# Attention with all 40 score tiles split: more low halves on GpSimd, nine high halves by transfers

## What was changed

All 40 tiles are split. GpSimd makes 12 low halves a head instead of 8. Nine tiles a head ("moved") get their high half from a transfer that GpSimd issues, from `pt` (float32) to `pt_h` (float32r), which rounds on the way; ScalarE then takes one exponential of such a tile, and its score buffer is free after that one. VectorE makes the low half of a moved tile six slots after its exponential, and of other tiles one slot after (before: two for all). The weighting by V lies 8 slots behind (before 6); there are 8 `pt`, 10 `pt_h` and 8 `pt_l` buffers (before 10, 9 and 9).

```diff
--- before.py
+++ after.py
@@ -551,9 +551,13 @@
 
 
 
-    LAG = 6
-    RAW = 10
-    RING = 9
+    LAG = 8
+    SOON = 1
+    LATE = 6
+    MOVES = 9
+    RAW = 8
+    RING = 10
+    LOWS = 8
     HALVES = 2
 
     def __init__(self):
@@ -579,9 +583,12 @@
         self.items = [(int(t), x) for t, x in sorted(timed, key=lambda y: y[0])]
         assert max(t for t, _ in self.items) < n
 
-        self.split = [i not in (4, 14, 24, 34) for i in range(n)]
-        assert sum(self.split) % self.RING == 0
-        self.low = [None if not x else "P" if i in (1, 6, 11, 17, 21, 26, 30, 37) else "D" for i, x in enumerate(self.split)]
+        self.split = [True] * n
+        assert sum(self.split) % self.RING == 0 and sum(self.split) % self.LOWS == 0
+        self.low = [None if not x else "P" if i in (3, 5, 9, 12, 16, 20, 23, 25, 32, 33, 37, 39) else "D" for i, x in enumerate(self.split)]
+        self.moved = [i in (6, 7, 10, 13, 19, 22, 24, 29, 31) for i in range(n)]
+        assert sum(self.moved) % self.MOVES == 0 and all(self.split[i] and self.low[i] == "D" for i, x in enumerate(self.moved) if x)
+        self.low = ["M" if x else self.low[i] for i, x in enumerate(self.moved)]
 
     def pieces(self, u):
 
@@ -592,14 +599,14 @@
 
         return P * (QG * self.groups[x[1]] + x[2] + 1)
 
-    def ring(self, s):
-
-        return sum(self.split[:s]) % self.RING
-
-    def ring_before(self, h, s):
+    def ring(self, s, size=RING):
+
+        return sum(self.split[:s]) % size
+
+    def ring_before(self, h, s, size=RING):
 
         order = [i for i, x in enumerate(self.split) if x]
-        at = order.index(s) - self.RING
+        at = order.index(s) - size
         return (h, order[at]) if at >= 0 else (h - 1, order[at])
 
     def present(self, h):
@@ -650,7 +657,8 @@
     plan = HeadPlan()
     N = len(plan.slots)
     NI = len(plan.items)
-    NS = sum(plan.split)
+    NA = sum(plan.split) - sum(plan.moved)
+    NM = sum(plan.moved) // plan.MOVES
     assert NI % 2 == 0 and N % plan.RAW == 0 and N % 2 == 0 and NG % 2 == 0 and len(plan.ahead) % 2 == 0
     BF16 = mybir.dt.bfloat16
     ROWS = 3 * HD
@@ -673,7 +681,7 @@
         turned = [sb(f"turned{b}", [2 * HQ, P]) for b in range(2)]
         pt = [sb(f"pt{k}", [P, HALF]) for k in range(plan.RAW)]
         pt_h = [sb(f"pt_h{k}", [P, HALF], F32R) for k in range(plan.RING)]
-        pt_l = [sb(f"pt_l{k}", [P, HALF], F32R) for k in range(plan.RING)]
+        pt_l = [sb(f"pt_l{k}", [P, HALF], F32R) for k in range(plan.LOWS)]
         ot = [sb(f"ot{k}", [VS, HALF]) for k in range(2)]
         share = sb("share", [P, QG])
         osum = sb("osum", [P, QG, HD])
@@ -697,8 +705,10 @@
         st_done = sem("st_done")
         exp_done = sem("exp_done")
         high_made = sem("high_made")
+        high_moved = [sem(f"high_moved{j}") for j in range(plan.MOVES)]
         low_p = sem("low_p")
         low_d = sem("low_d")
+        low_m = sem("low_m")
         pv_done = sem("pv_done")
         ot_copied = sem("ot_copied")
         o_made = sem("o_made")
@@ -716,15 +726,19 @@
                 body(h, h % 3)
 
         def high_ready(eng, h, s):
-            after(eng, high_made, NS * h + sum(plan.split[:s + 1]))
+            if plan.moved[s]:
+                m = sum(plan.moved[:s])
+                after(eng, high_moved[m % plan.MOVES], (h * NM + m // plan.MOVES) * 16 + 16)
+            else:
+                after(eng, high_made, NA * h + sum(plan.split[:s + 1]) - sum(plan.moved[:s + 1]))
 
         def low_ready(eng, h, s):
-            eng_low = {"P": low_p, "D": low_d}[plan.low[s]]
+            eng_low = {"P": low_p, "D": low_d, "M": low_m}[plan.low[s]]
             after(eng, eng_low, plan.low.count(plan.low[s]) * h + plan.low[:s + 1].count(plan.low[s]))
 
         def scores_read(eng, h, s):
 
-            if plan.split[s]:
+            if plan.split[s] and not plan.moved[s]:
                 high_ready(eng, h, s)
             else:
                 after(eng, exp_done, N * h + s + 1)
@@ -785,17 +799,34 @@
                                          pattern=[[1, P]], channel_multiplier=-1))
             pool.sem_inc(tables_made, 1)
 
+            passed = nc.alloc_semaphore("passed_pool")
+
+            def low(h, s):
+                _, g, k = plan.slots[s]
+                c = masked_columns(g, k)
+                r = plan.ring(s)
+                high_ready(pool, h, s)
+                before = plan.ring_before(h, s, plan.LOWS)
+                after(pool, pv_done, N * before[0] + before[1] + 1)
+                pool.tensor_tensor(pt_l[plan.ring(s, plan.LOWS)][:, c:], pt[s % plan.RAW][:, c:], wide(pt_h[r][:, c:]),
+                                   ALU.subtract).then_inc(low_p, 1)
+
+            def move_high(h, s):
+
+                _, g, k = plan.slots[s]
+                c = masked_columns(g, k)
+                before = plan.ring_before(h, s)
+                after_plainly(pool, passed, pv_done, N * before[0] + before[1] + 1)
+                after_plainly(pool, passed, exp_done, N * h + s + 1)
+                pool.dma_start(pt_h[plan.ring(s)][:, c:], pt[s % plan.RAW][:, c:]
+                               ).then_inc(high_moved[sum(plan.moved[:s]) % plan.MOVES], 16)
+
             def period(h, _):
                 for s in range(N):
-                    if plan.low[s] != "P":
-                        continue
-                    _, g, k = plan.slots[s]
-                    c = masked_columns(g, k)
-                    r = plan.ring(s)
-                    high_ready(pool, h, s)
-                    before = plan.ring_before(h, s)
-                    after(pool, pv_done, N * before[0] + before[1] + 1)
-                    pool.tensor_tensor(pt_l[r][:, c:], pt[s % plan.RAW][:, c:], wide(pt_h[r][:, c:]), ALU.subtract).then_inc(low_p, 1)
+                    if plan.moved[s]:
+                        move_high(h, s)
+                    elif plan.low[s] == "P":
+                        low(h, s)
             heads(pool, period)
 
         @block.vector
@@ -861,15 +892,15 @@
 
             def low(h, s):
 
-                if not exists(h) or plan.low[s] != "D":
+                if not exists(h) or plan.low[s] not in ("D", "M"):
                     return
                 _, g, k = plan.slots[s]
                 c = masked_columns(g, k)
                 r = plan.ring(s)
-                before = plan.ring_before(h, s)
+                before = plan.ring_before(h, s, plan.LOWS)
                 high_ready(dve, h, s)
                 after(dve, pv_done, N * before[0] + before[1] + 1)
-                dve.tensor_tensor(pt_l[r][:, c:], pt[s % plan.RAW][:, c:], wide(pt_h[r][:, c:]), ALU.subtract).then_inc(low_d, 1)
+                dve.tensor_tensor(pt_l[plan.ring(s, plan.LOWS)][:, c:], pt[s % plan.RAW][:, c:], wide(pt_h[r][:, c:]), ALU.subtract).then_inc({"D": low_d, "M": low_m}[plan.low[s]], 1)
 
             first = plan.period(-1)
             for _, x, n, d in first:
@@ -890,7 +921,10 @@
                     for half in range(2):
                         if more and plan.last_piece[half] + 1 == s:
                             w_high(h + 1, half)
-                    low(*back(h, s, 2, N))
+                    for by in (plan.LATE, plan.SOON):
+                        at = back(h, s, by, N)
+                        if plan.moved[at[1]] == (by == plan.LATE):
+                            low(*at)
                     for t, x, n, d in items:
                         if t == s and x[0] == "output":
                             share_out(h - x[2], x, d)
@@ -900,8 +934,10 @@
                         if more and plan.last_piece[half] + 1 == s:
                             w_low(h + 1, half)
             heads(dve, period)
-            for s in range(N - 2, N):
-                low(H - 1, s)
+            for s in range(N, N + plan.LATE):
+                for by in (plan.LATE, plan.SOON):
+                    if s - by < N and plan.moved[s - by] == (by == plan.LATE):
+                        low(H - 1, s - by)
             for i, (x, n, d) in enumerate(tail(plan)):
                 dve.wait_ge(o_made, NG * (H - 1) + x[1])
                 output(x, n, d, plan.buffer(H - 1, len(plan.present(H - 1)) + i))
@@ -1044,7 +1080,7 @@
                     high_ready(pe, h, s)
                     pe.matmul(p_o[u % 2][0:VS, c:], vs[b][:, k, 0:VS], pt_h[r][:, c:], start=first, stop=False)
                     low_ready(pe, h, s)
-                    last = pe.matmul(p_o[u % 2][0:VS, c:], vs[b][:, k, 0:VS], pt_l[r][:, c:], start=False, stop=final)
+                    last = pe.matmul(p_o[u % 2][0:VS, c:], vs[b][:, k, 0:VS], pt_l[plan.ring(s, plan.LOWS)][:, c:], start=False, stop=final)
                 else:
                     after(pe, exp_done, N * h + s + 1)
                     last = pe.matmul(p_o[u % 2][0:1 + HD, c:], wide(vs[b][:, k, VS:VC]), pt[s % plan.RAW][:, c:], start=False, stop=final)
```

## The program it belongs to

```python
scores = einsum('bqhd,bkhd->bhqk', q, k) * (1 / 32)
scores = where(causal, scores + slopes * rel, -inf)
attn = softmax(scores, axis=-1)
out = einsum('bhqk,bkhd->bqhd', attn, v)
h = h + (out @ w_proj + b_proj)
```

## The kernel as it stood

| | |
|---|---|
| time, median of 3 runs | 2711.47 us (2707.97 to 2712.0) |
| the profiled execution's own time | 2712.7 us |
| its span in the profile | 2710.9 us |
| PE / DVE / ACT / POOL busy over the span | 92% / 66% / 50% / 18% |
| `pt` exponential (ScalarE) | x1280, 545 ns mean |
| `pt_h` exponential (ScalarE) | x1152, 550 ns mean |
| `pt_l` subtraction on VectorE | x896, 703 ns mean |
| `pt_l` subtraction on GpSimd | x256, 1182 ns mean |
| mean granted TensorE clock | 0.964 of full speed |

### Its profile

How to read it: one execution, slowest core, us unless ns; L and a number is a source line. 1 busy time by engine, 2 the same in 40 slices (tenths; PEclk the granted TensorE clock), 3 DMA queues, 4 the chain that set the end, 5 groups by cost and what they waited for, 6 DMA issues and landing times. The chain is left out here.

```text
span 2710.9 us, 42747 instructions
## 1 busy us (share of the span) xinstructions
PE 2486.7 (92%) x11776; PEld 1702.7 (63%) x11776; DVE 1801.2 (66%) x3106; ACT 1351.4 (50%) x2944; POOL 476.5 (18%) x433
## 2 busy tenths in 40 slices
PE   7699999999589999999999999999999989998999
PEld 5577777777455555555555555555555547876887
DVE  6722222222289989898989898989898964435544
ACT  2211111111058777787778787878787871102010
POOL 5300000000012122222212221212222223211211
PEclk9999999999779999999999999999999999998999
DMA  5534433433523131212222221213131112112000
GB/s 169 152 126 133 133 118 124 132 126 102 134 51 73 37 73 36 66 43 62 47 52 57 47 62 42 67 37 72 37 72 37 37 39 79 46 40 94 39 31 39
DMA packets 70151, 200.60 MB, mean 74 GB/s; under 512 B 10460, under 2 KB 27868, under 8 KB 63708
## 3 DMA queue, kind: packets, MB, share of 16 engines
q1 hardware_dynamic: 62952, 174.90, 22.9%
q0 software_dynamic: 7040, 24.12, 3.2%
HBM read 122.15 MB, written 76.32 MB: 73 GB/s over the span
## 5 line engine op out<-in xcount | busy, mean ns | idle before, releaser
L922 ACT ACTIVATE pt<-p_t 128x512 f32<-128x512 f32 (+3 forms) x1280 | 696.5, 545 | 300.5 <-PE p_t L1028 165.1
L812 DVE TENSOR_REDUCE top<-p_s 128x1 f32<-128x1024 f32 (+7 forms) x768 | 685.9, 904 | 127.0 <-PE p_s L978 88.3
L927 ACT ACTIVATE pt_h<-p_t 128x512 fp32r<-128x512 f32 (+3 forms) x1152 | 633.9, 550 | 0.0
L872 DVE TENSOR_TENSOR pt_l<-pt,pt_h 128x512 fp32r<-128x512 f32 (+3 forms) x896 | 614.6, 703 | 18.8 <-ACT pt_h L927 12.2
L1025 PE MATMUL p_t<-qs,ks 100*128 100x512 f32 (+3 forms) x1280 | 522.1, 409 | 19.4 <-ACT pt_h L927 15.9
L798 POOL TENSOR_TENSOR pt_l<-pt,pt_h 128x512 fp32r<-128x512 f32 (+2 forms) x256 | 302.7, 1182 | 1196.5 <-ACT pt_h L927 1026.0
L978 PE MATMUL p_s<-ks,qs 100*128 100x512 f32 (+3 forms) x1280 | 421.3, 399 | 72.8 <-DVE top L812 47.3
L1045 PE MATMUL p_o<-pt_h,vs 128*65 128x512 f32 (+3 forms) x1152 | 448.1, 389 | 0.0
L1025 PEld LDWEIGHTS p_t<-qs,ks 100*128 100x128 f32 x1280 | 244.0, 191 | 288.3 <-ACT pt_h L927 199.7
L1047 PE MATMUL p_o<-pt_l,vs 128*65 128x512 f32 (+3 forms) x1152 | 422.1, 367 | 0.0
L99 PE MATMUL p_y<-xh,wq_h 128*128 128x512 f32 x768 | 306.3, 399 | 28.3 <-DVE y L511 18.6
(11 more groups left out here) (158 smaller groups left out, 2999.7 us busy)
## 6 DMA issues: line engine op xcount, KB each, us to landing
v_scratch<-v_out SPq DMA_DIRECT2D x32, 784.0 KB, 3.6
vs<-v_scratch SPq DMA_DIRECT2D x32, 784.0 KB
qs<-qh_scratch SPq DMA_DIRECT2D x64, 256.0 KB
ks<-kh_scratch SPq DMA_DIRECT2D x64, 256.0 KB
wq_raw<-in_w_qkv POOLq DMA_DIRECT2D x24, 512.0 KB, 4.2
h_scratch<-w_row SPq DMA_DIRECT2D x16, 512.0 KB, 4.6
qh_scratch<-y_h SPq DMA_DIRECT2D x32, 256.0 KB, 2.8
ql_scratch<-y_l SPq DMA_DIRECT2D x32, 256.0 KB, 3.3
```

What stands on the lines that cost most here:

```text
L812: dve.tensor_reduce(top[:, t, c // CHUNK:c // CHUNK + 1], p_s[buf][:, 0:width], AX_X, ALU.max).then_inc(item_used, 1)
L872: dve.tensor_tensor(pt_l[r][:, c:], pt[s % plan.RAW][:, c:], wide(pt_h[r][:, c:]), ALU.subtract).then_inc(low_d, 1)
L922: act.activation(pt[s % plan.RAW][:, c:], p_t[s % 2][:, c:], ACT.Exp).then_inc(exp_done, 1)
L927: act.activation(pt_h[r][:, c:], p_t[s % 2][:, c:], ACT.Exp).then_inc(high_made, 1)
```

## Forecast, written ahead of the run

The prediction took TensorE and VectorE together to bound the attention stage (93% and 90% busy). Its terms, -0.7 -0.5 +0.8 = -0.4 us a head, times 32, gave -13 us, so 2698 us, range 2655 to 2755.

## On the chip

Run time went up by 2.1%.

The changed kernel takes 2766.01 us (median of 4 runs, 2762.8 to 2774.23) against 2711.27 us (median of 4): 2.1% slower, ratio 1.0209 [1.0185, 1.0233]. The forecast was 2698 us, with a range to 2755.

A forecast was written before the change was run, and what follows sets the result against it.

The forecast's parts named there:

- the term for the transfers: Attention stage: nine GpSimd-issued transfers have 5.7 to 6.9 us, against 4.2 us landing for 512 KB; mostly in time.
- The strongest way to the other side: Transfers land late behind GpSimd's own subtractions, in-order VectorE stalls: 1.5 us a head more, 2746 us; chance of slower 0.38.
- VectorE's cost from GpSimd: Four more GpSimd subtractions cost VectorE about 1.5 us a head; half its idle time absorbed, 0.8 us reaches TensorE.
- The gain of the whole change: Attention heads: 0.4 us less a head, times 32, 13 us less, so 2698 us; chance of faster 0.49.
- The term for the four tiles that are now split: TensorE's weighting: four unsplit tiles a head go, saving 0.45 us a head, about 0.7 us with part of sequencer's gap.
- The relief of ScalarE: ScalarE loses nine high halves, gains four, some 3 us a head, mostly off the path: up to 0.5 us saved.

## Looking back

### Why the prediction was wrong

**The measured outcome and its cause.** The change made the kernel 55 us slower, 2711.3 to 2766.0 us, where 2698 us was forecast. The main cause is shown: three of the nine rounding transfers a head (slots 7, 10 and 13) fall into the loads of queries, keys and values for a later head, and land in 5.0 to 11.7 us instead of 2.3; a fourth (slot 6) joins them in one head of four. VectorE takes its work in order, so it stood before the low half of such a tile (87 us between 1000 and 2100 us), TensorE stood before the weighting (42.5 us for the transfer, 17.8 us for VectorE's low half), and ScalarE stood 156.3 us for a `pt` buffer that VectorE had still to read. With the loads cut to a sixteenth of their columns and all else in place, no engine waited for a transfer and the kernel took 2680.0 us: 86 us are this meeting of transfers and loads. (ScalarE still stood 121.6 us.) With the loads left whole and the tiles of slots 6, 7, 10 and 13 exchanged for those of slots 0, 1, 2 and 28, it took 2678.5 us. With slots 6, 7, 10 and 13 as the only moved tiles it took 142 us more than with no transfers at all (2823.9 against 2681.9 us).

**More than half of these 86 us came through the clock.** Between 1000 and 2100 us a head took 47.7 us with the change (923 score tiles, 40 a head) and 45.1 us with small loads (975). TensorE's idle time a head is 5.4 us against 4.3 us, its busy time 42.3 against 40.9, for the same 210 matmuls, at a granted clock of 0.93 against 0.97. So of 2.5 us a head 1.1 us are longer waits, and 1.4 us are matmuls that run slower. Cut into windows of 2 us, the windows at full clock show no slower matmuls with the change (159 ns of busy time for each, 162 ns with small loads). The added busy time lies in stretches of lower clock: 34 of them with the change, 18 with small loads. One stall in the timeline of the kernel after, and then the windows of 2 us around it (TensorE's busy time and matmuls first, the granted clock third from the end):

```profile
1590.16 0.45 PE L1083 MATMUL p_o<-pt_l,vs 128*65 128x512 f32 x1 [0.87 <-DVE pt_l L903]
...
1592.73 0.69 PE L1081 MATMUL p_o<-pt_h,vs 128*65 128x512 f32 x1 [1.47 <-DMA pt_h<-pt]
```

```profile
1588.00:1590.00 2.00, 1.29 (x7) 0.66 (x6) 2.00 (x2) 0.51 (x2) 1.71 (x2) 1.00 1.06 211
1590.00:1592.00 2.00, 1.10 (x5) 0.59 (x5) 0.71 (x2) 0.66 (x2) 0.06 (x1) 1.00 1.08 205
1592.00:1594.00 2.00, 1.14 (x2) 0.58 (x3) 1.20 (x2) 0.40 (x2) 0.00 (x0) 0.54 1.06 279
1594.00:1596.00 2.00, 2.00 (x6) 1.11 (x4) 1.69 (x3) 1.16 (x4) 0.05 (x1) 0.50 0.88 297
1596.00:1598.00 2.00, 2.00 (x6) 1.35 (x6) 1.62 (x3) 1.18 (x3) 1.22 (x1) 0.50 0.00 0
```

From 1588 to 1592 us TensorE is busy 2.4 of 4 us (1.29 and 1.10), and it stands for a transfer until 1592.7 us. Meanwhile the clock falls from 1.00 (2.4 GHz) to 0.50 (1.2 GHz), and for 4 us more TensorE is fully busy with six matmuls in 2 us, where it did about nine before the change. The 512-wide weighting takes 0.63 to 0.69 us where it takes 0.40 to 0.45 us at full clock. Not every stall is followed by this: the one at 1546 to 1548 us (busy 0.84 of 2 us) was not, and the kernel before, which has no such transfers, has nine stretches of lower clock of its own.

**The step that failed.** It was the term for the transfers. The forecast said of them "so they should mostly be in time", and its sum had no cost for them; they cost 86 us, 2.7 us a head. The landing time it went by, 4.2 us, came from a transfer of 512 KB in another stage. The page before already named what would be beside the new ones in this stage, loads of 256 and 784 KB issued by the sync queue for each head:

```profile
vs<-v_scratch SPq DMA_DIRECT2D x32, 784.0 KB
qs<-qh_scratch SPq DMA_DIRECT2D x64, 256.0 KB
ks<-kh_scratch SPq DMA_DIRECT2D x64, 256.0 KB
wq_raw<-in_w_qkv POOLq DMA_DIRECT2D x24, 512.0 KB, 4.2
```

The timeline before had them from 1507.3 us on, and then the DMA engines were full for 10 us (their share is the last figure but one), of which this is one window:

```profile
1507.26 0.34 SPq L749 DMA_DIRECT2D qs<-qh_scratch  x1
```

```profile
1508.00:1510.00 2.00, 1.92 (x10) 0.82 (x8) 2.00 (x3) 2.00 (x5) 0.41 (x1) 1.00 0.99 234
```

That was not laid against slots 6 to 13. The Trainium skill says in "DMA: Bandwidth & Descriptors", section "Issuing engines are not separate DMA queues", that transfers issued by different engines run on the same 16 DMA engines and interleave. The traces agree, and give the size: 2.3 us alone, 5.0 to 11.7 us beside the loads.

**The strongest way to the other side** was named, late transfers on which VectorE stalls, but for the wrong reason, GpSimd's own subtractions in front of them, and with 1.5 us a head for what cost 2.7 us (86 us over 32 heads). GpSimd was not the reason: nine transfers with four in other slots, behind the same twelve subtractions, had a median landing of 2.3 us and none above 3.4 us between 1000 and 2100 us, and no engine waited for one.

**VectorE's cost from GpSimd** was predicted at 1.5 us a head, by VectorE's wide subtractions taking 0.95 to 0.98 us instead of 0.64 to 0.69 us while GpSimd subtracts. With all highs by ScalarE and the twelve subtractions kept, VectorE was busy 42.6 us a head against 41.1. The number came out, but by luck. The 512-wide subtractions kept their mean (824 ns before, 821 ns in that run). What grew was the small product `o<-osum,share`, four a head, from a mean of 287 to 544 ns (1.0 us a head), and the 256-wide subtractions, from 415 to 663 ns. Nor did any loss show in the time: VectorE's idle time fell from 4.7 to 2.3 us a head (1044.84 of 1100 us over 24.5 heads), and the kernel ran 31 us faster than before.

**The gain of the whole change** was predicted at 13 us; with the transfers on time, or with none, it was 31 to 34 us. The term for the four tiles that are now split was about right: 0.45 us a head of weighting was predicted, and the weighting matmuls took 30.0 us a head without transfers against 30.6 us before. More weight lies on the distance of the low halves, for which the forecast had no term: without transfers, two slots behind instead of one cost 83 us (2765.4 against 2681.9 us). How the 31 us divide among the split tiles, the lag and the buffers stays open.

**The relief of ScalarE**, up to 0.5 us a head predicted for all nine tiles, came out otherwise. The five transfers that stay clear of the loads brought 38 us alone, 1.2 us a head, and took TensorE's wait for high halves from 48.1 to 20.5 us in 1100 us. But nine on time were worth nearly nothing (2678.5 and 2680.0 us against 2681.9 without any), so the other four gave back what the five had brought. Why is open. With all nine in their slots and small loads ScalarE waited 121.6 us for VectorE's low halves, which for moved tiles come six slots late, with eight `pt` buffers. With four of the tiles in other slots that wait was only 47.9 us, and the time was the same.

### What to carry to other kernels

Before a transfer is put on a path with a deadline, lay it in time beside all other DMA traffic of the period, not beside its own landing time elsewhere: a burst of loads that was harmless in the background can become what it waits behind. Price a stall of TensorE with the slower clock that can follow it. And when an engine works in order, the distance at which it takes up each piece of work can weigh more (83 us here) than the work that is moved.

### What was not expected of the hardware

A transfer of 256 KB from SBUF to SBUF that lands in 2.3 us alone took 7.5 and 9.4 us beside about 2.35 MB of loads, and 10.4 us (median) in the kernel with only four such transfers a head, though the loads were issued by another engine. One issued 1.2 us ahead of the first load landed in 2.3 us.

VectorE's small product `o<-osum,share` (128 columns, two inputs in SBUF) took 277 to 294 ns in all 96 cases before between 1000 and 2100 us, and up to 3194 ns after, with a median of 548. One of them in the timeline of the kernel after:

```profile
1537.55 1.34 POOL L811 TENSOR_TENSOR pt_l<-pt,pt_h 128x512 fp32r<-128x512 f32 x1 [2.05 <-PE p_o L1083]
...
1537.66 1.39 DVE L857 TENSOR_TENSOR o<-osum,share 128x128 f32 x1
```

It starts 0.11 us after GpSimd's subtraction and ends at 1539.05, 0.16 us after that one's end at 1538.89: it was held until the other was done. The Trainium skill, "SBUF — State Buffer", section "Who interferes with whom", says that a VectorE instruction with two SBUF inputs contends with a GpSimd instruction that reads SBUF, and calls the port pair that they share an exclusive lock. The trace agrees. So here the cost of GpSimd's work goes by which VectorE instructions start under it, and not only by its busy share.
